# A decoder layer on one core: cross scores computed a second time with keys on the partitions

## Chip, cores and metric

The kernel runs on one core of a Trainium2 chip. The metric is the device time of one execution in microseconds (us). Three runs of the kernel before took 577.76, 579.55 and 580.4 us, so the median is 579.55 us.

## What is computed

One decoder layer on 32 batches of 128 positions with 128 features, in three sublayers, each followed by a residual sum and a layer norm: retention with 16 heads of 8 features (scores times a fixed decay, no softmax), cross attention over a context with 16 heads, and a mixture of eight experts of which each position uses two. The parts that matter here are these two:

```python
scores = jnp.einsum('bhtd,bhsd->bhts', Q, K) / scale          # retention
ret = jnp.einsum('bhts,bhsd->bhtd', scores * Dmask[None], V)
...
scores = jnp.einsum('bhqd,bhkd->bhqk', q, k) / jnp.sqrt(jnp.float32(Hd))   # cross attention
attn = jax.nn.softmax(scores, axis=-1)
out = jnp.einsum('bhqk,bhkd->bhqd', attn, v)
```

## The kernel before

All arithmetic is in fp32. The layer's attention part is a software pipeline of 38 steps written out by hand. In step i each engine works on seven batches at once, b0 = i to b6 = i - 6: b0 is projected to values and gate, b1 gets its retention scores, b2 its retention output and residual, b3 its cross projections and cross scores, b4 its softmax, b5 its cross output and residual, b6 its router logits. Every engine has its own function `step(i)`, whose order of statements is the order of that engine's queue, and semaphores tie the queues together. Routing work for four batches is done every fourth step, in the two steps after the fourth batch's logits (`n1`, `n2` in VectorE's step). In steps 32 to 37 no new batch enters and the pipeline drains. After it, 71 tiles of 128 rows go through the experts, and a tail sums and normalises.

**Heads.** The 16 heads are four blocks of 32 partitions (j = 0 to 3), each with four heads (g). `scores` (L516) makes four matmuls, one for each j, on 32 of the array's 128 rows; the operand with four masked copies (`qg` for retention, `kxg` for cross) gives the four heads of a block in one 128x512 bank of PSUM. Retention scores lie with keys on the partitions, cross scores with queries on the partitions. Both use the four banks SC.

**Cross softmax.** VectorE takes the maximum of each head over the keys (`softmax_max`, L1038), subtracts it from PSUM into SBUF (`softmax_sub`, L1044), TensorE transposes the result 128x128 by 128x128 (`score_trans`, L523 to L532, 16 transposes a step) into two banks T0 and T1, ScalarE takes the exponentials (`exps`, L771 to L775), and TensorE multiplies them by the values (`values`, L534, 128x32 tiles). `score_trans` stands in PE's step in three places: its first four behind the transposes of the normalised rows (L585), eight behind the tail transposes (L629), four behind the output projections (L639).

**Retention products.** `decayed(j)` (L1028 to L1034) multiplies scores by the decay on VectorE for j = 0 to 2. The fourth bank is copied to SBUF by ScalarE (`ret_raw`, L852 to L855) and multiplied by GpSimd (L1411 to L1416). Ahead of the scores, ScalarE copies the key projection (`kT`, L790) and makes the four masked copies of the query (`query_groups`, L777, two of them ahead of x1n and two ahead of the router rows), all from PSUM.

**PE's order in a step** (L556 to L655): values of b2 and b5, `back` of b2 (transposes that need ScalarE's copy `oT_ret`), transposes of x1n and of the router rows (L578, L582), first `score_trans`, `back` of b5, projections of values, gate, router (L598 to L606), key and query projections for cross (L611, L612), retention scores of b1, tail transposes (L624, L627), eight `score_trans`, output projections (L635, L637), last `score_trans`, cross scores of b3 (L646), projections Wq and Wk of b0 (L654, L655). The cross scores wait for the retention products, since both use SC; Wq and Wk wait for the residual sums (`res`, L1151) on VectorE, which free their bank.

**VectorE's order** (L1021 to L1161): maxima and subtractions interleaved with small work for b2, then values and gate from PSUM, then in routing steps router work among the three `decayed`, then the two residual sums and their statistics.

## Time and profile before

| | |
|---|---|
| median of 3 runs | 579.55 us |
| the profiled execution's own time | 579.16 us |
| its span, first to last instruction | 577.4 us |
| busy share TensorE, VectorE, ScalarE, GpSimd | 89%, 76%, 73%, 55% |
| granted TensorE clock, mean over the span | 0.962 of full speed |
| PE starts the batch of Wq and Wk (L654) | every 10.4 to 11.9 us through the loop |

A busy share is the time in which at least one instruction of an engine is in flight. Matmuls overlap, and an engine's last instruction is counted until its modelled end, so a step of PE is better read from the starts of its groups than from its busy share. The loop is periodic: four steps make one period, since routing comes every fourth step.

### The profile page before, as it was taken

How to read it: one execution, taken by the hardware profiler on the slowest of the kernel's cores; microseconds unless marked ns; L12 is line 12 of the kernel's file. 1: busy time of each engine (PE TensorE's matmuls, PEld its weight loads, DVE VectorE, ACT ScalarE, POOL GpSimd, SP SyncE). 2: the span in 40 equal slices, each digit the busy share in tenths (PEclk: the TensorE clock that was granted, in tenths of full speed). 3: DMA queues.
4: the chain of work that ended last, by engine and by line, in shares of the span. 5: the costliest groups of instructions: out<-in, count | busy, mean ns of one | idle time of the engine just before them, and what ended most of it. 6: DMA issues, size and time to landing. Idle time of an engine off the chain costs nothing. (4 is left out here: it accounts for less than half of the span.)

```text
span 577.4 us, 18134 instructions
## 1 busy us (share of the span) xinstructions
PE 514.4 (89%) x5391; PEld 409.1 (71%) x5392; DVE 438.9 (76%) x1470; ACT 421.1 (73%) x1288; POOL 317.9 (55%) x497
## 2 busy tenths in 40 slices
PE   3689999989989989989989987766789999999984
PEld 2446777767767767767767765545689999999931
DVE  2548898998998998998998999664546565665425
ACT  2358999889889889889889887654636565655516
POOL 0534444446656656656656655314777787777700
PEclk9959999999999999999999999885899999999998
DMA  7354000000010010010010000011222222222174
GB/s 235 116 193 165 12 20 10 16 16 20 28 33 19 28 32 19 27 32 22 23 37 20 27 23 17 20 31 46 85 70 73 62 70 71 62 69 66 44 255 182
DMA packets 30953, 34.58 MB, mean 60 GB/s; under 512 B 5608, under 2 KB 24300, under 8 KB 30496
## 3 DMA queue, kind: packets, MB, share of 16 engines
q1 hardware_dynamic: 26496, 25.07, 14.4%
q0 software_dynamic: 4384, 8.60, 4.4%
q8 instruction: 38, 0.62, 0.5%
q14 instruction: 35, 0.29, 0.2%
HBM read 22.49 MB, written 11.61 MB: 59 GB/s over the span
## 5 line engine op out<-in xcount | busy, mean ns | idle before, releaser
L896 ACT ACTIVATE hT<-bank,w_cur 128x128 f32<-128x128 f32 x284 | 80.8, 373 | 58.0 <-PE bank L667 57.9
L1437 POOL DMA_INDIRECT y_by_token<-y_sb,y_ids x71 | 76.4, 1077 | 20.3 <-issue 16.4
L1044 DVE TENSOR_TENSOR y_all<-bank,mx 128x512 f32<-128x512 f32 x128 | 86.9, 680 | 0.0
L1038 DVE TENSOR_REDUCE mx<-bank 128x4 f32<-128x512 f32 x128 | 82.4, 682 | 5.7 <-PE bank L520 5.6
L667 PE MATMUL bank<-xtT,w_cur 128*128 128x128 f32 x568 | 79.9, 287 | 4.1 <-DVE xtT L1249 3.9
L667 PEld LDWEIGHTS bank<-xtT,w_cur 128*128 128x128 f32 x568 | 73.1, 201 | 4.7 <-DVE xtT L1249 4.1
L775 ACT ACTIVATE y_all<-bank 128x512 f32<-128x512 f32 x128 | 74.7, 624 | 2.1 <-PE bank L530 2.1
L676 PE MATMUL bank<-w_sb,hT 128*128 x568 | 75.4, 277 | 0.3 <-ACT hT L896 0.3
L530 PE MATMUL bank<-ident_sb,y_all 128*128 128x128 f32 x512 | 73.6, 277 | 0.2
L1034 DVE TENSOR_TENSOR y_all<-bank,y_all 128x512 f32<-128x512 f32 x96 | 61.8, 683 | 15.6 <-PE bank L520 15.6
L1379 POOL DMA_INDIRECT rows_by_expert<-row_buf,dest x64 | 63.7, 995 | 17.2 <-issue 15.8
L676 PEld LDWEIGHTS bank<-w_sb,hT 128*128 128x128 f32 x568 | 69.5, 193 | 1.0 <-issue 0.9
L537 PE MATMUL bank<-y_all,values_pad 128*32 128x128 f32 x2048 | 64.7, 278 | 2.6 <-DVE count_bf L1265 2.5
L1416 POOL TENSOR_TENSOR y_all<-ret_raw,y_all 128x512 f32<-128x512 f32 x32 | 41.1, 1284 | 44.0 <-ACT ret_raw L855 44.0
L537 PEld LDWEIGHTS bank<-y_all,values_pad 128*32 128x32 f32 x2048 | 55.0, 111 | 9.1 <-issue 3.9
L530 PEld LDWEIGHTS bank<-ident_sb,y_all 128*128 128x128 f32 x512 | 57.8, 142 | 1.3 <-issue 0.5
L783 ACT ACTIVATE kxg<-bank,cols_sb 128x128 f32<-128x128 f32 x128 | 48.0, 461 | 0.0
L1399 POOL TENSOR_TENSOR ret_m<-ret_n,gate_mul 128x128 f32<-128x128 f32 x32 | 14.6, 457 | 59.1 <-DVE ret_n L1087 59.1
L779 ACT ACTIVATE qg<-bank,cols_sb 128x128 f32<-128x128 f32 x128 | 39.5, 365 | 0.0
L520 PE MATMUL bank<-qg,kT 32*128 32x512 f32 x256 | 39.2, 684 | 0.0
L520 PE MATMUL bank<-kxg,qxT 32*128 32x512 f32 x256 | 37.4, 655 | 1.1 <-DVE y_all L1034 0.5
L1309 DVE TENSOR_TENSOR y_raw<-bank,w_cur 128x128 f32<-128x128 f32 x71 | 20.7, 291 | 23.1 <-PE bank L676 16.2
(158 smaller groups left out, 1074.8 us busy)
## 6 DMA issues: line engine op xcount, KB each, us to landing
xt<-rows_by_expert SPq DMA_DIRECT2D x71, 65.0 KB, 1.8
y_all<-y_by_token SPq DMA_DIRECT2D x16, 256.0 KB, 5.7
w1b_sb<-in_w1b SPq DMA_DIRECT2D x1, 2576.0 KB, 9.0
xT<-in_x_T SPq DMA_DIRECT2D x32, 64.0 KB, 1.9
ctxT<-in_ctx_T SPq DMA_DIRECT2D x32, 64.0 KB, 2.6
w_sb<-in_w SPq DMA_DIRECT2D x1, 2048.0 KB, 7.9
out<-y_all SPq DMA_DIRECT2D x8, 256.0 KB, 2.2
x_all<-in_x SPq DMA_DIRECT2D x1, 1536.0 KB, 6.6
```

Source lines behind the costliest of these rows:

```text
L520: mm(SC[j][:], k[rows_j, :], q[rows_j, :, :].rearrange("p g s -> p (g s)"), start=True, stop=True).then_inc(done, 1)
L530: last = nc.tensor.transpose(ST[u][:, g * S:(g + 1) * S], s_sub[:, u, g * S:(g + 1) * S], ident_sb[:])
L537: last = mm(dst[32 * g:32 * g + 32, j * S:(j + 1) * S], v[:, G * j + g, :], p[:, j, g * S:(g + 1) * S], start=True, stop=True)
L667: last = mm(UP[r % USLOT][:, c * TILE:(c + 1) * TILE], w1_cur[r][:, c * 128:(c + 1) * 128], xtT[r % HSLOT][:], start=True, stop=True)
L676: last = mm(DOWN[r % 2][:, 0:D], hT[r % HSLOT][:, c, :], w2_sb[:, bass.ds(e, 1), c, :].rearrange("p e d -> p (e d)"), start=(c == 0), stop ...
L775: act.activation(p_exp[:, u, :], ST[u][:], ACT.Exp, scale=SCALE).then_inc(x_exp, 1)
L896: act.activation(hT[r % HSLOT][:, c, :], UP[r % USLOT][:, c * TILE:(c + 1) * TILE], ACT.Gelu, bias=w1_cur[r][:, F + c:F + c + 1]).then_inc ...
L1034: v.tensor_tensor(p_ret[:, j, :], SC[j][:], decay_sb[:, j, :], ALU.mult).then_inc(ret_masked, 1)
L1038: v.tensor_reduce(mx[:, G * j:G * j + G], SC[j][:].rearrange("p (g s) -> p g s", g=G), AX.X, ALU.max).then_inc(x_max, 1)
L1044: v.tensor_tensor(s_sub[:, j, :].rearrange("p (g s) -> p g s", g=G), SC[j][:].rearrange("p (g s) -> p g s", g=G), mx[:, G * j:G * j + G].u ...
L1379: g.indirect_dma_start(rows_by_expert[:, :], bass.IndirectOffsetOnAxis(ap=dest[n % 3][:, r, k:k + 1], axis=0), row_buf[n % 3][:, r, k, :], ...
L1437: g.indirect_dma_start(y_rows, bass.IndirectOffsetOnAxis(ap=y_ids[r][:, 0:1], axis=0), y_sb[r][:], None, bounds_check=NOWHERE - 1, oob_is_ ...
```

## The change

Cross scores are computed twice. The first time is as before and gives VectorE the maxima alone. Four maxima for each block are split into three parts (`PARTS = 3`; two small subtractions, `max_part`, each leave what bfloat16 had cut off), transposed by one bfloat16 matmul against an identity, and copied by ScalarE to `mxT`. The second time (`scores_by_key`) the scores come with keys on the partitions, straight into T0 and T1: for each block four matmuls of 32 rows, 128x128, and four bfloat16 matmuls that add minus the maximum, in two pairs of blocks. The 16 transposes and the four subtractions go. The key projection moves up to stand with the transposition of the maxima.

For retention, `decayed` is made four times by VectorE; `ret_raw` and GpSimd's product go. ScalarE copies queries and keys in one 128x256 instruction and GpSimd makes the four masked copies from SBUF. Orders on ScalarE, VectorE and GpSimd change with it; `qxT` and `kxg` get two buffers; the load of a context waits for `keys_maxima` in place of `proj_x`. At the end of the loop PE waits for the last exponentials before the first expert tile.

```diff
-        ST = (T1, T1, T0, T1)
+        ST = (T1, T0, T1, T0)
...
-            def score_trans(b, u):
-                wait(pe, x_sub, 4 * b + u + 1)
...
+            def maxima_trans(b4, b3):
+                wait(pe, x_exp, 4 * upto(b4 - 1))
+                if on(b4):
+                    wait(pe, mx_parts, (PARTS - 1) * (b4 + 1))
+                if on(b3):
+                    wait(pe, ld_ctxT[b3 % 2], 16 * (b3 // 2 + 1))
+                    last = mm(T1[:, S:2 * S], W["k_w"], ctxT[b3 % 2][:], start=True, stop=True)
+                if on(b4):
+                    last = mm(T1[:, 0:S], mx_bf, ident_bf[:], start=True, stop=True)
+                last.then_inc(keys_maxima, 1)
+            def scores_by_key(b, pair, b5):
+                if pair == 0:
+                    wait(pe, mxT_ready, b + 1)
+                    wait(pe, kx_ready, G * upto(b + 1))
+                    wait(pe, x_tail_ready, upto(b5))
                 else:
-                    wait(pe, x_exp, 4 * b + (0, 1, 0, 2)[u])
+                    wait(pe, x_exp, 4 * b + 2)
                 for g in range(G):
-                    last = nc.tensor.transpose(ST[u][:, g * S:(g + 1) * S],
-                                               s_sub[:, u, g * S:(g + 1) * S], ident_sb[:])
-                last.then_inc(xs_trans, 1)
+                    for j in (2 * pair, 2 * pair + 1):
+                        rows_j = slice(32 * j, 32 * j + 32)
+                        mm(ST[j][:, g * S:(g + 1) * S], kxg[b % 2][rows_j, g, :], qxT[b % 2][rows_j, :],
+                           start=(g == 0), stop=False)
+                for g in range(G):
+                    for j in (2 * pair, 2 * pair + 1):
+                        rows_j = slice(32 * j, 32 * j + 32)
+                        last = mm(ST[j][:, g * S:(g + 1) * S], minus[rows_j, g, :], mxT[rows_j, :],
+                                  start=False, stop=(g == G - 1))
...
-                if on(b4):
-                    score_trans(b4, 0)
+                if on(b3) or on(b4):
+                    maxima_trans(b4, b3)
...
                 if on(b4):
-                    score_trans(b4, 1)
-                    score_trans(b4, 2)
+                    scores_by_key(b4, 0, b5)
...
+                if on(b3):
+                    wait(pe, ret_masked, J * upto(b1))
+                    wait(pe, qx_ready, b3 + 1)
+                    wait(pe, kx_ready, G * (b3 + 1))
+                    scores(qxT[b3 % 2], kxg[b3 % 2], x_scores)
                 if on(b4):
-                    score_trans(b4, 3)
+                    scores_by_key(b4, 1, b5)
...
-                if on(b1):
-                    wait(act, ret_scores, 4 * (b1 + 1))
-                    wait(act, ret_last_ready, b1)
-                    act.activation(ret_raw[:], SC[J - 1][:], ACT.Copy).then_inc(ret_raw_ready, 1)
-                if on(b4):
-                    exps(2)
-                    exps(3)
...
+                if on(b4):
+                    wait(act, keys_maxima, b4 + 2)
+                    wait(act, x_keys, 4 * b4)
+                    act.activation(mxT[:], T1[:, 0:S], ACT.Copy).then_inc(mxT_ready, 1)
...
                     act.activation(res_rstd[:, two], res_ln[:, two], ACT.Exp, scale=-0.5).then_inc(rstd_ready, 1)
+                if on(b4):
+                    exps(2)
+                    exps(3)
...
-                    softmax_sub(0)
                     softmax_max(2)
                     softmax_max(3)
-                    softmax_sub(1)
+                    max_part(0)
+                    max_part(1)
...
+                if on(b1):
+                    decayed(0)
+                    decayed(1)
+                    decayed(2)
+                    decayed(3)
...
+                if on(b1):
+                    wait(pool, qk_ready, b1 + 1)
+                    wait(pool, ret_scores, 4 * b1)
+                    g.tensor_tensor(qg[:], qk_sb[:, 0:1, :].to_broadcast([D, G, S]),
+                                    mask_cols.unsqueeze(2).to_broadcast([D, G, S]), ALU.mult).then_inc(qg_ready, 1)
...
-                    g.tensor_tensor(p_ret[:, J - 1, :], ret_raw[:], decay_sb[:, J - 1, :], ALU.mult).then_inc(ret_last_ready, 1)
```

## Rows read from the trace of the kernel before

**Rows 1.** The page's first part: busy time and share of each engine.

```profile
PE 514.4 (89%) x5391; PEld 409.1 (71%) x5392; DVE 438.9 (76%) x1470; ACT 421.1 (73%) x1288; POOL 317.9 (55%) x497
```

**Rows 2.** Busy time by windows, four steps in a row: length, engines, PEclk, DMA.

```profile
179.26:189.65 10.39, 10.23 (x133) 7.76 (x129) 9.67 (x27) 9.69 (x30) 6.63 (x12) 1.00 0.09 27
...
200.08:211.98 11.90, 10.69 (x138) 7.97 (x134) 11.90 (x46) 9.98 (x30) 7.09 (x13) 1.00 0.08 25
...
sum 43.37, PE 41.47 PEld 31.22 DVE 41.68 ACT 39.28 POOL 26.52; mean PE 10.37 PEld 7.81 DVE 10.42 ACT 9.82 POOL 6.63
```

**Rows 3.** Timeline of PE, one step: start, duration, line, operation, [idle before, releaser].

```profile
179.25 0.49 PE L654 MATMUL bank<-xT,w_sb 128*128 128x128 f32 x2
179.58 0.39 PE L655 MATMUL bank<-xT,w_sb 128*128 128x128 f32 x2
179.89 1.95 PE L537 MATMUL bank<-y_all,values_pad 128*32 128x128 f32 x64
181.78 0.66 PE L543 MATMUL bank<-ident_sb,oT_ret 128*128 128x128 f32 x4
182.28 0.33 PE L578 MATMUL bank<-ident_sb,x1n 128*128 128x128 f32 x1
182.76 0.33 PE L582 MATMUL bank<-ident_sb,row_buf 128*128 128x128 f32 x1 [0.16 <-ACT row_buf L808]
182.93 0.60 PE L530 MATMUL bank<-ident_sb,y_all 128*128 128x128 f32 x4
...
184.47 0.29 PE L606 MATMUL bank<-wr_sb,x2T 128*128 128x12 f32 x2
184.62 0.47 PE L611 MATMUL bank<-ctxT,w_sb 128*128 128x128 f32 x2
...
185.24 1.14 PE L520 MATMUL bank<-qg,kT 32*128 32x512 f32 x8
186.31 0.33 PE L624 MATMUL bank<-ident_sb,tail 128*128 128x128 f32 x1
...
186.58 1.04 PE L530 MATMUL bank<-ident_sb,y_all 128*128 128x128 f32 x8
187.46 0.47 PE L635 MATMUL bank<-w_sb,tailT 128*128 128x128 f32 x2
...
188.57 1.14 PE L520 MATMUL bank<-kxg,qxT 32*128 32x512 f32 x8
189.64 0.38 PE L654 MATMUL bank<-xT,w_sb 128*128 128x128 f32 x1
```

**Rows 4.** Timeline of PE in a routing step: the wait for the residual sum.

```profile
211.97 0.35 PE L654 MATMUL bank<-xT,w_sb 128*128 128x128 f32 x1 [0.40 <-DVE res L1151]
```

**Rows 5.** Costliest groups by form, 113.4 to 330.2 us: count, busy, mean ns, idle before.

```profile
L1044 DVE TENSOR_TENSOR y_all<-bank,mx 128x512 f32<-128x512 f32 x80 | 54.5, 681 | 0.0
...
L1416 POOL TENSOR_TENSOR y_all<-ret_raw,y_all 128x512 f32<-128x512 f32 x21 | 26.9, 1283 | 30.3 <-ACT ret_raw L855 30.3
L779 ACT ACTIVATE qg<-bank,cols_sb 128x128 f32<-128x128 f32 x80 | 24.7, 364 | 0.0
...
L855 ACT ACTIVATE ret_raw<-bank 128x512 f32<-128x512 f32 x20 | 12.7, 634 | 0.0
...
L933 DVE TENSOR_TENSOR l_sub<-gl,l_max 128x16 f32<-128x16 f32 x5 | 2.0, 407 | 0.0
...
L552 PE MATMUL bank<-hot_sum,count_bf 128*128 128x8 bf16 x5 | 0.8, 166 | 0.0
```

**Rows 6.** Timelines of DVE and ACT in the step of rows 3.

```profile
186.46 1.89 DVE L1034 TENSOR_TENSOR y_all<-bank,y_all 128x512 f32<-128x512 f32 x3 [0.61 <-PE bank L520]
...
188.20 1.13 ACT L775 ACTIVATE y_all<-bank 128x512 f32<-128x512 f32 x2
```

**Rows 7.** Timeline of PE in the drain of the pipeline.

```profile
356.68 0.66 PE L543 MATMUL bank<-ident_sb,oT_ret 128*128 128x128 f32 x4 [1.86 <-ACT oT_ret L801]
...
368.43 0.30 PE L578 MATMUL bank<-ident_sb,x1n 128*128 128x128 f32 x1 [2.81 <-ACT x1n L797]
```

More of the change, by code:

```diff
@@ L574, in step @@
                 if on(b3) or on(b6):
-                    wait(pe, qk_ready, 5 * upto(b1))
+                    wait(pe, qk_ready, upto(b1))
                     if on(b3):
@@ L827, in step @@
                     act.activation(ret_rstd[:], ret_ln[:], ACT.Exp, scale=-0.5).then_inc(ret_rstd_ready, 1)
+                if on(b4):
+                    wait(act, keys_maxima, b4 + 2)
+                    wait(act, x_keys, 4 * b4)
+                    act.activation(mxT[:], T1[:, 0:S], ACT.Copy).then_inc(mxT_ready, 1)
+                if on(b3):
+                    key_groups(range(G))
+                if batch(i - 2) is not None and batch(i - 2) < NB - 1:
+                    gate_pair(batch(i - 2))
+                if on(b3):
+                    wait(act, proj_x, b3 + 1)
+                    wait(act, x_keys, 4 * (b3 - 1))
+                    act.activation(qxT[b3 % 2][:], MA[:, 0:S], ACT.Identity,
+                                   bias=cols_sb[:, COL_QB:COL_QB + 1]).then_inc(qx_ready, 1)
+                if on(b2) or on(b5):
+                    wait(act, tail_trans, tails(i))
+                    act.activation(tailT[:, two, :].rearrange("p k s -> p (k s)"), MB[:, two.start * S:two.stop * S],
+                                   ACT.Copy).then_inc(tailT_ready, 1)
+                if on(b4):
+                    exps(0)
+                    exps(1)
                 if on(b1):
@@ L1089, in step @@
                                     ALU.subtract, ALU.mult).then_inc(ret_n_ready, 1)
-                if on(b4):
-                    softmax_sub(3)
+                if on(b5):
+                    wait(dve, den_ready, b5 + 1)
+                    wait(dve, tail_trans, tails(i - 1))
+                    v.tensor_tensor(tail[:, 1, :].rearrange("p (h d) -> p h d", d=DH), heads(T0[:], 0, DH),
+                                    den_r[:].unsqueeze(2).to_broadcast([S, H, DH]), ALU.mult).then_inc(x_tail_ready, 1)
                 if on(b0) or on(b3) or on(b6):
@@ L1114, in step @@
                     language_rec(n1)
-                if on(b5):
-                    wait(dve, den_ready, b5 + 1)
-                    wait(dve, tail_trans, tails(i - 1))
-                    v.tensor_tensor(tail[:, 1, :].rearrange("p (h d) -> p h d", d=DH), heads(T0[:], 0, DH),
-                                    den_r[:].unsqueeze(2).to_broadcast([S, H, DH]), ALU.mult).then_inc(x_tail_ready, 1)
-                if n2 is not None:
-                    hot_positions(n2)
                 if n1 is not None:
@@ L1157, in step @@
                     v.bn_aggr(res_mv[:, k, :], res_stats[:, k, :]).then_inc(res_mv_ready, 1)
+                if n1 is not None:
+                    top_values(n1)
                 if n1 is not None:
@@ L1253, in _ @@
             v.memset(l_exp[:], 0.0).then_inc(pads_ready, 1)
+            v.memset(mx[:], 0.0).then_inc(pads_ready, 1)
             v.memset(hot_sum[:], 0.0).then_inc(pads_ready, 1)
@@ L1402, in step @@
                     g.tensor_tensor(tail[:, 0, :], ret_m[:], gate_add[b2 % 2][:], ALU.add).then_inc(ret_tail_ready, 1)
+                if on(b3):
+                    wait(pool, x1_ready, b3 + 1)
+                    wait(pool, res_ready[0], b3 + 1)
+                    g.tensor_tensor(x_all[:, b3, :], x1n[:], R["o_b"], ALU.add).then_inc(x1o_ready, 1)
+                b12 = i - 12
+                if on(b12) and b12 < B - R4:
+                    send_row(b12)
                 if on(b1):
```

162 lines of the change are left out of this document (67 added, 95 removed).

## The prediction

> **What bounds the kernel now.** I read the shares first: TensorE 89%, VectorE 76%, ScalarE 73% [rows 1]. Over the whole span they don't tell which engine sets the pace, so the loop comes next, in windows of one step each. A plain step takes 10.39 us, in which PE is in flight for 10.23, VectorE for 9.67 and ScalarE for 9.69; a routing step takes 11.90, and VectorE fills all of it [rows 2]. So two engines take turns: PE in three steps of four, VectorE in the fourth. Four steps sum to 43.37 us, 10.84 a step [rows 2], which is 0.45 above the plain one.
>
> In flight is not busy, so I then went through one plain step by the starts on PE's timeline, from Wq at 179.25 to the next Wq at 189.64 [rows 3]. Eight transposes go from 186.58 to 187.46: 0.11 us each, back to back. Nearly every stretch follows the one before at that pace. What is lost is: about 0.1 us whenever the array goes from full matmuls to 32-row or 32-column ones or back (scores start at 185.24, the next kind at 186.31: 1.07 for 0.11 of loading and two records of four times 0.11 on each row group, plus 0.1), and one true wait, 0.48 from x1n to the router rows (182.28 to 182.76) for a transposition of 0.11, so 0.37 waited for ScalarE [rows 3]. PE is therefore the bound of a plain step, with 0.37 us of slack. In the routing step PE waits for VectorE's residual sum [rows 4]. Whatever relieves VectorE and ScalarE can give back at most 0.37 in each step and the 0.45 of the routing; whatever lengthens PE's queue is paid in full.
>
> **The change on PE, for a plain step.** Out: 16 transposes at 0.11, so -1.76 us [rows 3].
>
> In, first pair of blocks. The 1.14 us in which eight records of 512 columns (two for each of four fp32 matmuls) run [rows 3] would be eight times 0.44, 3.5 us, one after another; so different row groups run side by side, and each has two records behind each other. A pair uses two row groups. Each has four heads of two records of 128 columns: 8 x 0.11 = 0.88. Then come four bfloat16 matmuls for each group. No row has one of 128 columns. The bounds are about 0.02 (the small bfloat16 matmuls of the ranks, eight columns, lie in flight for 0.166 like any other and are limited by issue [rows 5]) and 0.11 (fp32 of that width). I take half of the upper, 0.055, because one record in place of two passes over the operand is nearest to half an fp32 record; 0.22 for four. With 0.10 to switch in, 0.11 for a load that nothing covers and 0.09 to switch out, the first pair costs 1.40. The second pair follows the cross scores, which use the same 32-row shape: no switch and no uncovered load, 0.88 + 0.22 = 1.10; up to 0.1 more if a switch is paid there.
>
> The Trainium skill, page "TensorE: Matmul & The Clock Gate", section "Back-to-back issue gap", gives about 81 ns for each matmul in a stream of bfloat16 loads and matmuls with 128 columns. By that figure, not shown by any run here, the eight would cost 0.2 us a step more than I take, and the time would come out at some 593 us (an estimate).
>
> The maxima: one bfloat16 matmul, 0.05 to 0.16 with the next load, taken as 0.10. The key projection costs the same in its new place. The query projection now starts alone behind the row-tiled scores, but leaves no gap behind the router's 12 columns (184.47 to 184.62 [rows 3]); these cancel within 0.05.
>
> The wait for the router rows shrinks: between ScalarE's copy of the retention output and the router rows two masked copies of 0.364 [rows 5] give way to one copy. I take 0.10 left, so -0.27. The plain step without other waits: 10.39 - 1.76 + 1.40 + 1.10 + 0.10 - 0.27 = **10.96 us**.
>
> **The other engines.** VectorE loses four subtractions (mean 0.681 [rows 5], 0.60 apart when back to back, as the products are [rows 6]) and gains a fourth product of 0.60 and two small subtractions; the nearest row is 0.407 for 128x16 [rows 5], so -1.8 + up to 0.8. ScalarE loses four masked copies and a 0.634 copy [rows 5] and gains two smaller ones. Neither can set the step's length then, 1 to 1.5 us below PE. GpSimd trades 1.283 us for a like product [rows 5], now between the query copy and the retention scores: the copy ends some 2.5 us ahead of the scores, which covers 1.28; without cover it would be 1.3 a step. Its x1 and router copies behind it have a whole step to land. SP's context loads wait for an earlier semaphore, but still for the same value projection, so they start as before.
>
> New waits on PE. The cross scores now need four products. The first starts 0.08 after the scores' end (185.24 + 1.14 to 186.46) and three take 1.89 [rows 6], so the fourth ends 2.56 after the scores, at 188.94 on this clock. PE's own work in between is query projection 0.33 (as 179.25 to 179.58), tail 0.27, first pair 1.40, output projections 0.52, from 186.31 [rows 3] to 188.83. So about 0.15 of waiting, with a semaphore. The second pair, Wq and Wk are queued behind it, then the whole next step. The last two exponentials (1.13 [rows 6]) must end before the values of the softmax, PE's second stretch: 0.64 of Wq and Wk and 0.9 of retention values cover them. The maxima need 2.5 us of VectorE and get them while PE does 1.89 of values and two transposes; covered. Routing work now sits behind the four products: it delays the residual sum, but the second pair, 1.10, covers most; I take 0.10 a step for what is left, bounds 0 and the old 0.45.
>
> **The sum.** 10.96 + 0.15 + 0.10 = 11.21 against 10.84: +0.37 in each of 28 full steps, +10.4 us. In the four drain steps PE waits for VectorE and ScalarE, 1.86 and 2.81 us in single waits [rows 7]; removing four slots of 0.60 could give 4 x 2.4 = 9.6, while exponentials that stand alone could cost 4 x 1.13 = 4.5. I take -3, between the two. The copies ahead of step 2 (selection, identity, memset) cost 0 to 1; I take 0.5. Together +7.9: against the profiled execution's 579.16 (577.4 of span, 1.8 around it, 0.4 below the median) the forecast is **587 us**.
>
> **The rivals.**
> - *Level.* The new waits don't show, since 0.25 is a difference of long sums: 10.96, +0.12 x 28 = 3.4, less 3, plus 0.5: 580. For it: VectorE and ScalarE gain over 1 us of room. Against it: the fourth product is bound by VectorE's own pace.
> - *Faster.* The place is the drain, the price 9.6. The point: the loop stays at 10.84, for which the bfloat16 matmuls must take the low bound (0.02, -0.28 a step), and the drain steps fall from about 11.8 to 9.4. Then 570. For it: VectorE's waits there are long [rows 7]. Against it: 10.39 in flight 10.23 [rows 2] leaves no room for more work on PE.
> - *Two row groups don't overlap* when they alternate. Each pair then takes 8 x 0.11 + 4 x 0.055 = 1.10 more, 2.2 a step, 70 us over 32 steps: 657. Against it: four do overlap [rows 3], and each of the pair writes a bank of its own.
>
> **How the numbers follow.** Forecast (PE's queue longer, 582 to 605) 0.55; level 0.25; faster 0.15; no overlap 0.05. With 0.5% (2.9 us) as what a measurement of this kernel can tell: faster 0.15, same 0.25, slower 0.60. The unknown ends all together would reach from 565 (bfloat16 low, no waits, drain -9.6) to 619 (bfloat16 at 0.11, routing 0.45 as now, a switch before the second pair, drain +4.5), but they won't all fall together: 573 to 605 leaves out about 0.2, the last rival and part of the third and first.
>
> **What would show it.** Right: plain steps of about 11 us on PE's timeline, pairs of 1.3 and 1.1 us, VectorE and ScalarE idle 1.5 us or more in each step, their waits for PE, a short wait of the cross scores for the fourth product, routing steps no longer 1.5 above the others. Wrong: pairs of over 2 us (no overlap), pairs under 1 us, plain steps at 10.4 or below, or waits of PE for ScalarE's last exponentials or the maxima of half a us and more, which would put the time above 605.

## The result and the profile after

The changed kernel takes **592.85 us** (median of four runs, 590.57 to 597.08) beside 579.43 for the kernel before (four runs on the same chip, 577.76 to 580.4): a ratio of 1.024, interval 1.018 to 1.031. The forecast was 587 us, slower. The profiled execution is the longest of its four, 597.08 us with a span of 595.4, so the two traces differ by 18.0 us where the medians differ by 13.4. I use the traces for where the time lies, and the medians for how much it is. How long its drain is hangs on the granted clock, which differs between executions (see the two ends, below).

First the shares, as in [rows 1]: the page's first part of the changed kernel.

```profile
PE 543.5 (91%) x6447; PEld 440.2 (74%) x6448; DVE 401.3 (67%) x1441; ACT 386.1 (65%) x1160; POOL 311.5 (52%) x497
```

VectorE falls from 438.9 to 401.3 us and ScalarE from 421.1 to 386.1, as meant; PE rises from 514.4 to 543.5. Next, three marks on PE's timeline cut the span in four: the third batch of Wq and Wk (L687, before L654), the last batch of them, and the first up-projection of the experts (L700, before L667). Of the changed kernel:

```profile
30.19 0.80 PE L687 MATMUL bank<-xT,w_sb 128*128 128x128 f32 x2 [1.26 <-DVE res L1175]
...
356.24 0.49 PE L687 MATMUL bank<-xT,w_sb 128*128 128x128 f32 x2
...
412.23 1.92 PE L700 MATMUL bank<-xtT,w_cur 128*128 128x128 f32 x8
```

and the same marks of the kernel before:

```profile
27.30 0.49 PE L654 MATMUL bank<-xT,w_sb 128*128 128x128 f32 x2 [0.95 <-DVE res L1151]
...
342.05 0.46 PE L654 MATMUL bank<-xT,w_sb 128*128 128x128 f32 x2 [0.40 <-DVE res L1151]
...
392.99 1.27 PE L667 MATMUL bank<-xtT,w_cur 128*128 128x128 f32 x5
```

| stretch | before | after | difference |
|---|---|---|---|
| start, to the third batch of Wq and Wk | 27.30 | 30.19 | +2.9 |
| loop, the 29 steps from there to the last | 314.75 | 326.05 | +11.3 |
| drain, to the first up-projection | 50.94 | 55.99 | +5.05 |
| experts, to the end of the span | 184.4 | 183.2 | -1.2 |

**The loop** is 0.39 us longer in each step. The windows of four steps, cut at the starts of Wq as in [rows 2] (the last two cuts 0.05 and 0.02 early):

```profile
187.60:198.63 11.03, 11.00 (x166) 8.59 (x162) 8.45 (x27) 8.65 (x25) 6.33 (x12) 1.00 0.09 27
...
209.72:221.44 11.72, 11.30 (x170) 8.84 (x166) 10.82 (x37) 8.81 (x26) 6.20 (x12) 1.00 0.09 25
...
sum 44.90, PE 44.32 PEld 34.60 DVE 36.99 ACT 34.94 POOL 25.25; mean PE 11.08 PEld 8.65 DVE 9.25 ACT 8.74 POOL 6.31
```

A plain step is 11.03 us instead of 10.39, a routing step 11.72 (11.78 from Wq to Wq, 209.71 to 221.49) instead of 11.90, the four 44.90 instead of 43.37: 11.22 a step. VectorE, in flight for 9.67 of 10.39 before, now has 2.6 us of room. Where the 11.03 go is read from PE's timeline, as in [rows 3], of the first of these steps:

```profile
187.60 0.49 PE L687 MATMUL bank<-xT,w_sb 128*128 128x128 f32 x2
...
190.62 0.27 PE L613 MATMUL bank<-ident_sb,x1n 128*128 128x128 f32 x1
190.80 0.33 PE L617 MATMUL bank<-ident_sb,row_buf 128*128 128x128 f32 x1
...
191.20 0.22 PE L545 MATMUL bank<-ident_bf,mx 128*128 128x128 bf16 x1
191.29 0.66 PE L579 MATMUL bank<-ident_sb,oT_x 128*128 128x128 f32 x4
...
194.18 0.27 PE L662 MATMUL bank<-ident_sb,tail 128*128 128x128 f32 x1
194.38 1.16 PE L560 MATMUL bank<-qxT,kxg 32*128 32x128 f32 x16
...
195.70 0.49 PE L669 MATMUL bank<-w_sb,tailT 128*128 128x128 f32 x2
196.02 0.39 PE L671 MATMUL bank<-w_sb,tailT 128*128 128x128 f32 x2
196.44 1.14 PE L533 MATMUL bank<-kxg,qxT 32*128 32x512 f32 x8
197.42 1.05 PE L560 MATMUL bank<-qxT,kxg 32*128 32x128 f32 x16
198.31 0.39 PE L565 MATMUL bank<-mxT,minus 32*128 32x128 bf16 x8
198.63 0.49 PE L687 MATMUL bank<-xT,w_sb 128*128 128x128 f32 x2
```

Read the starts, since the durations overlap. The first pair, from the end of the last tail transposition (194.18 + 0.11) to the output projection at 195.70, takes 1.41. The second, from 197.42 to 198.63, takes 1.21, of which 0.09 is the switch out to full matmuls that the step before already paid behind its cross scores: 1.12. The maxima take 0.09 (191.20 to 191.29). The wait for the router rows is 0.07 (190.80 less 190.62 and 0.11 for the transposition) and was 0.37. The cross scores start 0.42 behind the second output projection, which takes 0.22: 0.10 of switch, as elsewhere, and 0.10 of waiting for VectorE's fourth product.

### The profile page after: what moved, and what is told of

It is laid out like the page before. It is cut to its first block and busy times, and to the rows that moved or that the text cites. A ratio compares the mean times of both kernels' runs of the same rounds, so it can differ in the third digit from the quotient of the medians.

```text
span 595.4 us, 20063 instructions
## 1 busy us (share of the span) xinstructions
PE 543.5 (91%) x6447; PEld 440.2 (74%) x6448; DVE 401.3 (67%) x1441; ACT 386.1 (65%) x1160; POOL 311.5 (52%) x497
## 5 line engine op out<-in xcount | busy, mean ns | idle before, releaser
L809 ACT ACTIVATE y_all<-bank 128x512 f32<-128x512 f32 x128 | 69.5, 595 | 46.3 <-PE bank L565 46.3
L1064 DVE TENSOR_TENSOR y_all<-bank,y_all 128x512 f32<-128x512 f32 x128 | 79.4, 681 | 15.8 <-PE bank L533 15.4
L1466 POOL DMA_INDIRECT y_by_token<-y_sb,y_ids x71 | 79.6, 1121 | 17.3 <-issue 13.8
L560 PEld LDWEIGHTS bank<-qxT,kxg 32*128 32x128 f32 x1024 | 67.1, 193 | 21.7 <-issue 12.2
L700 PE MATMUL bank<-xtT,w_cur 128*128 128x128 f32 x568 | 79.7, 286 | 3.4 <-DVE xtT L1275 3.4
L700 PEld LDWEIGHTS bank<-xtT,w_cur 128*128 128x128 f32 x568 | 73.1, 201 | 3.7 <-DVE xtT L1275 3.5
L560 PE MATMUL bank<-qxT,kxg 32*128 32x128 f32 x1024 | 73.7, 284 | 0.8 <-ACT y_all L809 0.8
L1418 POOL TENSOR_TENSOR qg<-qk_sb,cols_sb 128x512 f32<-128x512 f32 x32 | 33.2, 1039 | 63.2 <-ACT qk_sb L833 61.4
L1440 POOL TENSOR_TENSOR gate_s<-gate_r,gl 128x128 f32<-128x128 f32 x32 | 14.4, 451 | 69.1 <-ACT gate_r L885 69.1
L533 PE MATMUL bank<-qg,qk_sb 32*128 32x512 f32 x256 | 39.3, 686 | 3.1 <-POOL qg L1418 3.1
L1272 DVE CAST y_ids<-xt 128x1 int32<-128x1 f32 x71 | 10.8, 152 | 36.7 <-issue 23.2
L1332 DVE COPY w_cur<-w1b_sb 128x644 f32 x63 | 32.9, 522 | 0.0
```

Of the source, the lines that this page charges most:

```text
L533: mm(SC[j][:], k[rows_j, :], q[rows_j, :, :].rearrange("p g s -> p (g s)"), start=True, stop=True).then_inc(done, 1)
L560: mm(ST[j][:, g * S:(g + 1) * S], kxg[b % 2][rows_j, g, :], qxT[b % 2][rows_j, :], start=(g == 0), stop=False)
L700: last = mm(UP[r % USLOT][:, c * TILE:(c + 1) * TILE], w1_cur[r][:, c * 128:(c + 1) * 128], xtT[r % HSLOT][:], start=True, stop=True)
L809: act.activation(p_exp[:, u, :], ST[u][:], ACT.Exp, scale=SCALE).then_inc(x_exp, 1)
L1064: v.tensor_tensor(p_ret[:, j, :], SC[j][:], decay_sb[:, j, :], ALU.mult).then_inc(ret_masked, 1)
L1466: g.indirect_dma_start(y_rows, bass.IndirectOffsetOnAxis(ap=y_ids[r][:, 0:1], axis=0), y_sb[r][:], None, bounds_check=NOWHERE - 1, oob_is_ ...
```

## Experiments

All ratios are to the kernel before, run on the same chip. Runs of one kernel lie mostly 4 to 10 us apart, in one case 13, so a change of a few us shows in the lengths of steps before it shows in medians.

### Does the overlap of two row groups come for free?

```diff
-                for g in range(G):
-                    for j in (2 * pair, 2 * pair + 1):
+                for j in (2 * pair, 2 * pair + 1):
+                    for g in range(G):
                         ...
                         mm(ST[j][:, g * S:(g + 1) * S], kxg[b % 2][rows_j, g, :], qxT[b % 2][rows_j, :],
```

> The fp32 matmuls of a pair are issued block by block (four of one row group, then four of the other) in place of in turns; the work is the same. Theory A (two row groups run side by side only because their matmuls stand next to each other in PE's queue): a pair takes 0.8 to 0.9 us more, up to 1.7 a step, 640 to 648 us. Theory B (each row group takes its matmuls from far ahead in the queue): pairs stay at 1.1 us and the time at 593. Theory C (the two row groups never ran side by side, and the pair's time has another reason): no change either, and pairs stay at 1.1.

625.11 us, ratio 1.076 (1.066 to 1.085): between theories A and B, and against C. PE's timeline of this kernel, one first pair:

```profile
191.14 1.37 PE L560 MATMUL bank<-qxT,kxg 32*128 32x128 f32 x13
192.25 0.23 PE L565 MATMUL bank<-mxT,minus 32*128 32x128 bf16 x1
192.36 0.27 PE L560 MATMUL bank<-qxT,kxg 32*128 32x128 f32 x1
...
193.00 0.49 PE L669 MATMUL bank<-w_sb,tailT 128*128 128x128 f32 x2
```

The pair now takes 1.86 from its first start to the output projection (191.14 to 193.00) instead of 1.32 (194.38 to 195.70). The bfloat16 matmuls of the first block run between the last fp32 ones of the second, so part of the second block still overlaps the first; the rest stands alone. A plain step grows from 11.03 to 12.02 us (184.36 to the next Wq at 196.38). So two row groups do run side by side, but here fully only because the loop alternates between them. The rival of the prediction (no overlap, 657 us) is refuted for the kernel as written, and half of it would have come with another order of two loops.

### What the bfloat16 matmuls cost

This kernel leaves out the subtraction of the maxima from the second scores.

```diff
-                for g in range(G):
-                    for j in (2 * pair, 2 * pair + 1):
-                        ...
-                        last = mm(ST[j][:, g * S:(g + 1) * S], minus[rows_j, g, :], mxT[rows_j, :],
```

> The change without the sixteen bfloat16 matmuls of a step: minus the maximum is not added to the scores, everything else stays. Theory A (PE's queue sets the pace): each pair 0.23 us shorter; of the first pair's 0.23 part is lost in the cross scores' wait for the fourth product, so a plain step goes from 11.03 to between 10.6 and 10.8, and the time falls by 8 to 14 us to 579 to 585. Theory B (VectorE's or ScalarE's chain sets the pace, PE only fills it): under 3 us, 590 to 593.

592.01 us, ratio 1.022 (1.013 to 1.030): no difference that the medians resolve. PE's timeline shows where it went:

```profile
189.03 1.16 PE L560 MATMUL bank<-qxT,kxg 32*128 32x128 f32 x16
190.12 0.49 PE L664 MATMUL bank<-w_sb,tailT 128*128 128x128 f32 x2
190.45 0.39 PE L666 MATMUL bank<-w_sb,tailT 128*128 128x128 f32 x2
191.09 1.14 PE L533 MATMUL bank<-kxg,qxT 32*128 32x512 f32 x8 [0.26 <-DVE y_all L1059]
192.07 1.06 PE L560 MATMUL bank<-qxT,kxg 32*128 32x128 f32 x16
193.06 0.49 PE L682 MATMUL bank<-xT,w_sb 128*128 128x128 f32 x2
```

Each pair is shorter by some 0.23 (the first from 1.32 to 1.09, the second from 1.21 to 0.99): eight bfloat16 matmuls in two row groups, four one after another, 0.057 us each. The plain step falls only by one of the two, to 10.81 (182.25 to 193.06): what the first pair gives back becomes a longer wait of the cross scores for VectorE's fourth product (0.64 behind the start of the second output projection, instead of 0.42). So the plain step is in theory A's range and the median in theory B's: on the trace the loop is 6.0 us shorter (320.0 from the third to the last Wq, beside 326.05), and why the median falls by only 0.8 is open.

### The two ends

GpSimd waits for the first loads only behind its first masked copies, and the last batch's second scores are made for all four blocks at once, into the four banks that no later scores need.

```diff
-            pool.wait_ge(ld_rows, 16)
-            pool.wait_ge(ld_first, 16)
             for i in range(8):
...
+                if i == 1:
+                    pool.wait_ge(ld_rows, 16)
+                    pool.wait_ge(ld_first, 16)
...
+                if b == B - 1 and pair == 1:
+                    return
+                blocks, dst = (range(J), SC) if b == B - 1 else ((2 * pair, 2 * pair + 1), ST)
```

> The change with two edits at the ends of the loop alone: GpSimd waits for the first loads of x only behind its first masked copy, and the last batch writes its second scores for all four blocks at once into the four banks that are then free. Theory A (the extra time outside the loop is the wait of the first retention scores for GpSimd, 2.4 us, and the longer chain of the last softmax, some 5 us): the start gains 2 to 2.5 us, the drain 2 to 3.5, and the time is 587 to 589, with the loop unchanged at 11.03 a plain step. Theory B (both ends are covered, by loads at the start and by GpSimd's row sends at the end): under 1.5 us in all, 592 to 593.

591.51 us, ratio 1.019 (1.010 to 1.029). The start in the changed kernel, first on GpSimd's timeline, then on PE's:

```profile
13.67 0.45 POOL L1421 TENSOR_TENSOR x_all<-x_all,rows_sb 128x128 f32<-128x128 f32 x1 [13.11 <-DMA x_all<-in_x]
14.08 1.03 POOL L1418 TENSOR_TENSOR qg<-qk_sb,cols_sb 128x512 f32<-128x512 f32 x1
```

```profile
15.26 2.09 PE L533 MATMUL bank<-qg,qk_sb 32*128 32x512 f32 x8 [3.10 <-POOL qg L1418]
```

The masked copies stand behind an addition that waits for the load of the first eight batches of x (512 KB, issued at 7.6), although ScalarE's copy of queries and keys is done at 10.88. With the wait moved, the first retention scores start at 11.76, and PE's timeline has

```profile
26.45 0.80 PE L689 MATMUL bank<-xT,w_sb 128*128 128x128 f32 x2 [1.25 <-DVE res L1177]
...
352.99 0.49 PE L689 MATMUL bank<-xT,w_sb 128*128 128x128 f32 x2
...
392.32 1.17 PE L562 MATMUL bank<-qxT,kxg 32*128 32x128 f32 x32
...
397.39 1.94 PE L575 MATMUL bank<-y_all,values_pad 128*32 128x128 f32 x32
...
403.36 1.92 PE L702 MATMUL bank<-xtT,w_cur 128*128 128x128 f32 x8
```

The start is 3.7 us shorter (26.45 beside 30.19), the drain 5.6 (352.99 to 403.36, 50.4). Four row groups take 32 records in the time in which two took 16. The changed kernel's drain, for comparison:

```profile
399.19 1.16 PE L560 MATMUL bank<-qxT,kxg 32*128 32x128 f32 x16
...
401.80 2.08 PE L560 MATMUL bank<-qxT,kxg 32*128 32x128 f32 x16 [0.81 <-ACT y_all L809]
...
406.27 1.94 PE L573 MATMUL bank<-y_all,values_pad 128*32 128x128 f32 x32
```

From the first pair to the values it takes 7.1 us, with the four blocks at once 5.1: the second pair had to wait for ScalarE's exponentials to empty the two banks, and nothing else was left to do meanwhile. But only a part of these 2.0 us is that round. The second pair takes 2.54 from its start to its exponentials (401.80 to 404.34), the first 1.48 (399.19 to 400.67), for the same work at another granted clock: 1.06 of the 2.0 is the clock.

The rest of the 5.6 lies ahead of the last batch, where PE has the same queue in both kernels. From the next to last tail transposition to the last one it takes 13.66 in the changed one (385.30 to 398.96, granted clock 0.53) and 8.81 here (383.28 to 392.09, granted clock 1.00); the step before is 1.2 shorter in the changed one. A fairer pair are two other kernels of this document, in whose traces the clock holds until some 41 us after the last Wq: the changed kernel with the fourth product put back (next section), which keeps the two rounds and differs in the drain only by that product in its first step, and the one with both ends mended and the copies in pieces, which has the four blocks at once. Their drains take 49.49 and 48.35, so the second round costs some 1.1 (an estimate, since these two differ in more than the round). By windows, the stretch from 24.8 to 41.9 us after the last Wq and the sum up to the first up-projection, first of the changed kernel, then of that with the fourth product put back:

```profile
381.04:398.14 17.10, 15.24 (x118) 11.57 (x119) 7.91 (x40) 8.22 (x24) 4.95 (x7) 0.50 0.18 44
...
sum 55.99, PE 46.32 PEld 35.72 DVE 29.36 ACT 31.87 POOL 19.65; mean PE 15.44 PEld 11.91 DVE 9.79 ACT 10.62 POOL 6.55
```

```profile
377.91:395.01 17.10, 12.93 (x170) 10.24 (x170) 10.13 (x55) 10.05 (x29) 6.90 (x9) 0.96 0.18 49
...
sum 49.49, PE 38.75 PEld 29.81 DVE 29.21 ACT 32.35 POOL 22.23; mean PE 12.92 PEld 9.94 DVE 9.74 ACT 10.79 POOL 7.41
```

The kernel before takes 50.94. So the longer drain of the changed kernel's trace is in the main the clock, 0.50 of full speed in this stretch beside 0.96, and only some 1.1 of it the chain.

The times follow the trace only in part: the profiled executions are 7.9 us apart, the medians 1.3, and the intervals of the two ratios overlap; the median lies between the two theories. That the start is shorter and that one round goes is shown on the trace; how many us of the median they are worth isn't settled by these runs.

### One half of the change at a time

First, in the kernel before, the queries alone: one copy by ScalarE, masked copies by GpSimd, first in its step; the first loads are waited for as in the run on the ends.

```diff
-                    act.activation(kT[:], MB[:, S:2 * S], ACT.Copy).then_inc(qk_ready, 1)
-                    query_groups(range(2))
+                    act.activation(qk_sb[:].rearrange("p k s -> p (k s)"), MB[:, 0:2 * S], ACT.Copy).then_inc(qk_ready, 1)
...
+                    g.tensor_tensor(qg[:], qk_sb[:, 0:1, :].to_broadcast([D, G, S]),
+                                    mask_cols.unsqueeze(2).to_broadcast([D, G, S]), ALU.mult).then_inc(qg_ready, 1)
```

> The kernel before with one part of the change: ScalarE copies queries and keys in one instruction and GpSimd makes the four masked copies (and waits for its first loads only where it needs them); cross softmax and the fourth product on ScalarE and GpSimd stay as before. Theory A (PE bounds the plain step and its one wait is the router rows', which hangs on ScalarE's copies): that wait of 0.37 us nearly goes, plain steps go from 10.39 to 10.05 to 10.15, routing steps hardly change as VectorE fills them, and the time falls by 6 to 9 us to 570 to 574. Theory B (GpSimd is late with the masked copies, since its row sends stand ahead of them): retention scores wait by up to 1 us a step, and the time stays or rises to 600.

599.3 us, ratio 1.031 (1.022 to 1.041). My theory fell, and the second has the time but another reason. The wait for the router rows is gone, but steps grew to 11.2 us early in the loop. Later, where GpSimd's row sends stand ahead of its masked copies, plain steps stay at 10.37. In an early step, on the timelines of VectorE, GpSimd and PE:

```profile
70.71 0.97 DVE L1057 SCALAR_TENSOR_TENSOR res_shift<-res_mv,res_rstd 128x2 f32<-128x2 f32 x1
```

```profile
70.63 1.04 POOL L1383 TENSOR_TENSOR qg<-qk_sb,cols_sb 128x512 f32<-128x512 f32 x1 [1.12 <-ACT qk_sb L788]
```

```profile
72.75 0.66 PE L544 MATMUL bank<-ident_sb,oT_ret 128*128 128x128 f32 x4 [0.73 <-ACT oT_ret L798]
```

VectorE's shift, 128x2 elements, lasts 0.97 us and ends with GpSimd's operation (71.67); in the same place of the kernel before it lasts 0.15. ScalarE's x1n waits for it (1.17 us, until 71.72), the retention output behind x1n is late, and PE waits. The later part of the loop has the same hold: from 113 us on, the steps behind a routing step mostly grow from 10.65 to 11.9, and in two periods the routing step itself from 11.9 to 14.5. In such a step the shift lasts 1.43 (175.29 to 176.72) and ends with the copies (175.65 to 176.70). By the trace, the last 21 steps are 11.5 us longer than in the kernel before, more than the early ones lose.

Then the retention half whole: the same, with the fourth product on VectorE.

```diff
+                    decayed(3)
...
-                    act.activation(ret_raw[:], SC[J - 1][:], ACT.Copy).then_inc(ret_raw_ready, 1)
...
-                    g.tensor_tensor(p_ret[:, J - 1, :], ret_raw[:], decay_sb[:, J - 1, :], ALU.mult).then_inc(ret_last_ready, 1)
```

> The kernel before with the retention half of the change whole: one copy of queries and keys by ScalarE, masked copies of the queries by GpSimd, the fourth retention product by VectorE (and the first loads waited for later on GpSimd). The cross softmax stays as before. Theory A (the loss of the whole change lies in the cross half, and the queries alone lost because of GpSimd's heavy list): without its 1.28 us product GpSimd has room, and the router rows no longer wait: 575 to 583 us, plain step 10.2 to 10.4. Theory B (VectorE is the engine that ends last as soon as the router row's wait is gone, so 0.6 us more on it is all on the path): plain step 10.8 to 11.0, the whole 600 us or more.

613.2 us, ratio 1.059 (1.050 to 1.067): the second theory's time, with a plain step 0.6 above its range. GpSimd's masked copies, first in its step here, now meet the shift in three steps of four, and VectorE's fourth product is on the path too. PE's two waits on the timeline of a plain step, which takes 11.63 us (Wq at 192.07, the next at 203.70):

```profile
195.41 0.66 PE L544 MATMUL bank<-ident_sb,oT_ret 128*128 128x128 f32 x4 [0.73 <-ACT oT_ret L796]
...
202.63 1.14 PE L521 MATMUL bank<-kxg,qxT 32*128 32x512 f32 x8 [0.36 <-DVE y_all L1023]
```

Last, the other half, with the queries still on GpSimd: the changed kernel with the fourth product back on ScalarE and GpSimd.

```diff
-                    decayed(3)
...
+                    act.activation(ret_raw[:], SC[J - 1][:], ACT.Copy).then_inc(ret_raw_ready, 1)
...
+                    g.tensor_tensor(p_ret[:, J - 1, :], ret_raw[:], decay_sb[:, J - 1, :], ALU.mult).then_inc(ret_last_ready, 1)
```

> The changed kernel with the fourth retention product put back on ScalarE (copy, 0.64 us) and GpSimd (1.28 us); all else as changed, so the cross half with the queries on GpSimd. Theory A (in the changed kernel the cross scores wait for VectorE's fourth product, 0.1 us of a plain step beyond the switch): that 0.1 goes, plain step 10.9 to 10.95, 588 to 592 us. Theory B (GpSimd's list is then as full as in the run with the queries alone, and its masked copies or its product come late): plain step as it was or longer, 595 to 605 us.

590.42 us, ratio 1.022 (1.013 to 1.030). The first theory has the time and the plain step: the wait for the fourth product goes and a plain step is 10.92 (171.48 to 182.40 on PE's timeline). But a routing step grows from 11.78 to 12.4, which neither theory had: PE waits 0.60 there (at 162.27) for ScalarE's copy of the retention output, and in the changed kernel it doesn't (at 167.32). So VectorE's fourth product costs 0.10 us in a plain step and saves 0.6 in a routing one; on the whole it is worth about nothing. The halves don't add up: the retention half alone costs 33 us by the medians and the rest alone 10, where the whole costs 13. The longer of the two waits above, 0.73, comes with the order of GpSimd's list (in the changed kernel its masked copies stand later in the step, behind the shift); the shorter, 0.36, with a VectorE that the cross half has not emptied. That these two make up the whole difference is not shown.

### Is VectorE held by GpSimd?

The masked copies as four operations of 128x128, first in the kernel before with the queries on GpSimd, then in the changed kernel with both ends mended.

```diff
-                    g.tensor_tensor(qg[:], qk_sb[:, 0:1, :].to_broadcast([D, G, S]),
-                                    mask_cols.unsqueeze(2).to_broadcast([D, G, S]), ALU.mult).then_inc(qg_ready, 1)
+                    for k in range(G):
+                        piece = g.tensor_tensor(qg[:, k, :], qk_sb[:, 0, :],
+                                                mask_cols[:, k:k + 1].to_broadcast([D, S]), ALU.mult)
+                    piece.then_inc(qg_ready, 1)
```

> The kernel before with the queries on GpSimd, as in the run that was 3 per cent slower, but the masked copies written as four operations of 128x128 in place of one of 128x512. Theory A (a VectorE operation that has only small tiles in SBUF is held until the GpSimd operation beside it ends: the shift of the residual took 0.97 us in place of 0.15): now it is held for a quarter at most, so the early steps fall from 11.2 to 10.5 or less and the whole to 580 to 588 us, although four operations of some 0.46 us are 0.8 us longer for GpSimd. Theory B (the shift is late for another reason): 597 to 602 us, as one operation, or more for the longer list.

583.0 us, ratio 1.006 (1.002 to 1.009), 16 us below the same kernel with one operation (1.031 to 1.006 by the ratios), though GpSimd works longer for it: VectorE's and GpSimd's timelines of an early step.

```profile
71.66 0.33 DVE L1057 SCALAR_TENSOR_TENSOR res_shift<-res_mv,res_rstd 128x2 f32<-128x2 f32 x1
```

```profile
71.58 1.48 POOL L1384 TENSOR_TENSOR qg<-qk_sb,cols_sb 128x128 f32<-128x128 f32 x4 [1.14 <-ACT qk_sb L788]
```

The shift is held for one piece, 0.33 in place of 0.97, and the early steps fall from 11.2 to 10.55.

> The changed kernel with both ends mended (first loads waited for later on GpSimd, the last batch's scores of all four blocks at once), and GpSimd's masked copies written as four operations of 128x128 in place of one of 128x512. Theory A (VectorE's two small products of the maxima are held by GpSimd's long operation, 1.20 us for two in place of about 0.3, and in a routing step the maxima are waited for 0.6 us): a routing step falls from 11.8 to 11.2 to 11.4, the plain one stays at 11.03, the whole 587 to 590 us. Theory B (the routing work itself makes the maxima late): routing step 11.7 to 11.9, whole 591 to 594 us.

584.9 us, ratio 1.011 (1.001 to 1.021), below the first theory's 587 to 590. The same hold cost the changed kernel its routing steps. VectorE's timeline of the changed kernel, the two small subtractions that split the maxima, in a routing step and in a plain one:

```profile
167.43 1.20 DVE L1077 TENSOR_TENSOR mx<-mx 128x16 f32<-128x16 f32 x2
...
189.20 0.38 DVE L1077 TENSOR_TENSOR mx<-mx 128x16 f32<-128x16 f32 x2
```

In the routing step they meet GpSimd's copies (167.56 to 168.60); in the plain one they are over before (190.34). PE's transposition of the maxima waits for them, 0.60 us. With four pieces, on VectorE's timeline:

```profile
161.98 0.56 DVE L1079 TENSOR_TENSOR mx<-mx 128x16 f32<-128x16 f32 x2
```

and the routing step falls from 11.78 to 11.25, the plain one stays at 11.03: the first theory's steps.

Not every VectorE operation on SBUF is held. In the kernel before, VectorE's two residual statistics, from SBUF to SBUF, take what they take alone (0.28 each) inside GpSimd's product (178.05 to 179.34):

```profile
178.27 0.48 DVE L1154 BATCH_NORM_STATS2 res_stats<-res 128x6 f32<-128x128 f32 x2
```

### What bounds the kernel before, once the router rows don't

In the run with four pieces on the kernel before, a plain step was still 10.37 us although PE no longer waited for the router rows. Its key projection now waited for VectorE's normalized retention. So the statistics of the retention were moved ahead of one subtraction; then two steps of each period had ScalarE copy the retention output first; then the whole chain went ahead of the third subtraction as well.

```diff
-                    softmax_sub(1)
                 if on(b2):
                     wait(dve, ret_back, b2 + 1)
                     v.bn_stats(ret_stats[:], heads(MA[:], 0, DH)).then_inc(ret_stats_ready, 1)
...
+                if on(b4):
+                    softmax_sub(1)
```

> The kernel before with the queries on GpSimd in four pieces, and VectorE's statistics of the retention heads one operation earlier (ahead of the second subtraction of the scores), since in the run with four pieces the plain step stayed at 10.37 us although the router rows' wait was gone: TensorE's key projection then waits 0.4 us for VectorE's normalized retention, at the end of that chain. Theory A (these two, GpSimd's hold on VectorE and this chain, are what ended last): plain step 10.0 us, whole 572 to 577 us, faster than the kernel before. Theory B (another chain ends at the same time, so the wait only moves again): plain step 10.3 to 10.4, whole 581 to 585 us.

580.67 us, ratio 1.000 (0.997 to 1.003), plain step 10.31: the second theory's step, the wait only moved.

```diff
+                routing = batch(i - 1) is not None or batch(i - 2) is not None
+                if routing:
+                    heads_out()
...
+                if not routing:
+                    heads_out()
```

> As the run with the statistics earlier, and in the two steps after a finished routing batch ScalarE copies the retention heads ahead of the normalized residual (which waits there for VectorE behind the routing work, and holds the heads up for 0.9 and 0.4 us). Theory A: 1.2 us less for each of some seven batches, 6 to 9 us below the run without it. Theory B (TensorE then waits for the normalized residual itself): 0 to 3 us less.

581.09 us, ratio 1.003 (1.000 to 1.006): nothing gained.

```diff
+                if on(b2):
+                    wait(dve, ret_stats_ready, b2 + 1)
+                    v.bn_aggr(ret_mv[:], ret_stats[:]).then_inc(ret_mv_ready, 1)
                 if on(b4):
                     softmax_sub(1)
...
                 if on(b4):
+                    softmax_sub(2)
                     softmax_sub(3)
```

> As the run with the statistics earlier, but with the whole chain of the normalized retention ahead on VectorE: statistics and their aggregate directly behind the last maximum, and the third subtraction of the scores behind the normalized retention. In that run VectorE worked from the end of the scores to the normalized retention without a gap, 5.33 us, and moving the statistics alone took only 0.06 us off. Theory A (this unbroken chain on VectorE sets the plain step of the kernel before, beside the router rows): one subtraction of 0.6 us less in it, the key projection's wait of 0.35 us goes, plain step 10.0 us, whole 572 to 576 us. Theory B (another chain ends at the same time): plain step 10.2 to 10.35, whole 578 to 583 us.

583.08 us, ratio 1.006 (1.002 to 1.009): the second theory, at the upper end of its times. PE's timeline says why:

```profile
192.98 1.14 PE L521 MATMUL bank<-qg,qk_sb 32*128 32x512 f32 x8 [0.44 <-DVE y_all L1039]
```

The key projection (L612, at 191.85) no longer waits; the retention scores behind it do, for VectorE's last subtraction, since they need the banks of the cross scores. In each of these orders VectorE has four maxima and four subtractions to do between the cross scores and the next retention scores, with small work between; here it works from 187.02 to 192.93 without a gap. The plain step of this kernel is 10.41 (Wq at 186.93 and 197.34).

## Why the prediction was right, and where it was wrong

**PE's queue: right, term by term.** First pair 1.40 against 1.41, second 1.10 against 1.12, maxima 0.10 against 0.09, router rows 0.10 left against 0.07, wait for the fourth product 0.15 (semaphore included) against 0.10. The plain step was to be 10.96 + 0.15 = 11.11 and is 11.03; the last two terms make the difference. The key and query projections and the router's logits, said to cancel within 0.05, take 0.77 in both kernels (184.47 to 185.24 before; 0.23 at 190.97, 0.22 at 192.46 and 0.32 at 193.75 after). That two row groups overlap is right, and the first experiment shows that it hangs on the order of the loops.

**The bfloat16 matmul: right, 0.055 taken, 0.057 measured.** The Trainium skill, page "TensorE: Matmul & The Clock Gate", section "Back-to-back issue gap", gives about 81 ns for each in a stream of 128 columns, and by it the forecast would have been some 593 (an estimate), which is what the kernel takes. The trace does not agree with the figure here: 0.32 us lie between the first of them and the next kind of matmul (198.31 to 198.63), 0.09 of which is the switch, for four in each of two row groups. That estimate met the time because other terms were off.

**Routing steps: the mean right, the reason not.** I took 0.10 a step for routing work that the second pair doesn't cover. It is 11.22 - 11.03 = 0.19, and comes mostly from elsewhere: VectorE's small subtractions for the maxima, which I had called covered, are held by GpSimd's 1.04 us operation, and the maxima are 0.60 late. That the shorter plain step makes up for it, 11.22 against 11.21 forecast, is luck. The loop term, +10.4 for 28 steps, is +11.3 for 29.

**The drain: a term that left out the clock.** The step that failed is "I take -3, between the two"; the trace has +5.05 to the first up-projection, +3.9 with the experts. I priced VectorE's slots that go, and the exponentials that stand alone as an upper bound, and the granted clock not at all. Up to the third of the five tail transpositions of the drain the changed kernel is ahead by 1.25 (29.06 after the last Wq beside 30.31), so the sign was right there; it loses 3.4 and 2.9 in the two steps behind. By windows its clock is 1.00 up to 380.2, with PE in flight for 8.93 of the last 12 us there, then 0.53 of full speed up to 395.0 and 0.64 in the 12 us after, near the lower of the two levels (1.2 of 2.4 GHz). In the kernel before it was 0.88 in 366 to 380 and 0.75 in 380 to 393.

The changed kernel with the fourth product put back has the same two rounds of the last softmax, and its clock holds for 16 us more: its drain is 49.49, 1.45 below the kernel before. So with the clock held the term has the forecast sign and half its size; one reason for the half is the last softmax, a chain of pair, exponentials, pair, exponentials, values, whose second round costs some 1.1. With the clock low it is +5.05. What PE did before does not tell the two apart: in the first 24.8 us of the drain it is in flight for 20.95 in both. The traces without the bfloat16 matmuls and with the pairs block by block, which also keep the two rounds, fall to 0.50 and 0.51 at the same place and take 54.4 and 61.5. Why the clock held in one of the four is open, and so is which of the two drains the median has.

**The start: mis-sized.** I took 0.5 for the copies ahead of the loop and had +2.9. The masked copies moved to a queue where an addition ahead of them waits for a load. I had followed the new queue for the steady loop and not for its first step. The second batch's Wq comes at 17.28 instead of 14.85, and at 16.90 to 17.04 in three other kernels with the same start; their third comes at 28.31 to 29.82, so a part of the 2.9 varies from trace to trace.

**What bounds the kernel: incomplete.** "PE is therefore the bound of a plain step, with 0.37 us of slack" holds for PE's waits, but VectorE's chain ended within 0.1 of it: without the router rows' wait the kernel before keeps 10.37 in a plain step, and each reordering of VectorE moved the wait and took at most 0.06 off the step. So the 0.27 that the prediction takes off comes only because the same change empties VectorE. That is what the change buys; its price, 10.96 + 0.27 - 10.39 = 0.84 us of PE in a plain step, is more than the 0.37 that PE waits for there.

**The rivals.** Level (580) needed the loop's small waits not to show and the drain to give 3: the waits were there, and the drain of this trace did the opposite. Faster (570) needed the drain to give 9.6. Neither was near. By the traces (18.0 seen, 7.9 forecast) 2.4 of the miss lie in the start, 6.9 in the drain with the experts and 0.9 in the loop; by the medians it is 5.9 in all.

**No version beats the kernel before.** The best are level with it: the queries on GpSimd in pieces and the statistics moved, 1.000 (0.997 to 1.003). Of those that keep the change, both ends mended and the copies in pieces come nearest, 1.011.

## What to carry to other kernels

When an engine at its limit takes work over from one that merely looks full, count both chains between the same two events: relief is worth no more than the waits that the full engine still has. A step that moves to another queue must be followed there in the first and in the last round as well, where the loop's cover is missing. Compare the granted clock of a drain before looking for a chain in it. And when small operations of one engine have odd durations, see what runs beside them before ordering anything anew.

## What the runs showed of the hardware

- Some small VectorE operations on SBUF that meet a GpSimd operation on SBUF last until that one ends: the shift of 128x2 took 0.97 us beside a GpSimd operation of 1.04, 0.33 when that is cut in pieces of 0.40, 0.15 alone; two subtractions of 128x16 took 1.20 instead of 0.38. Others are not held: the statistics of the residual, on SBUF alone, took 0.28 each beside a product of 1.29. What decides it is not tested here. VectorE's maxima, which read PSUM, keep theirs: in the kernel before two take 1.28 us beside GpSimd's additions (181.21 to 182.49, the addition at 181.80) and 1.29 beside its row sends (at 179.34). Cutting one operation of 1.04 into four that take 1.48 together made one kernel 16 us faster.
- Matmuls on different row groups overlap to the extent that the queue alternates between them: a pair of blocks takes 1.32 us alternating and 1.86 block by block, and four groups take 32 records in the time of 16 in two.
- The granted clock can differ where PE has done the same work before: after 24.80 us of drain with PE in flight for 20.95 in both, the next 17.10 us had 0.50 of full speed in the changed kernel and 0.96 in the one with the fourth product put back, and the drains took 55.99 and 49.49 us.
